# Nine steps of a batch planned together in a fused token-embedding, attention, product-key-memory and expert kernel, with another order of ready pieces

## The edit

All nine steps of a batch (and, ahead of the loop, the steps -3 to 0 together) go to `plan` in one call, with the dependences between chains of different steps given by name; GpSimd's fetches become pieces of their own in place of a fixed landing time. Among pieces that can begin within 0.1 us of the earliest, the new `plan` takes on TensorE first whatever is no `lookup` piece (those are known by their estimate of 0.95 us), then on all engines the shorter piece, and only then the one with the longer chain behind it. Many estimates of durations are lower or otherwise changed. The instructions themselves, their buffers and semaphores stay as they are; only their order in each engine's program differs.

```diff
-def ops(at=0, **us):
-
-    return at, tuple(us.items())
-
-
-LANDING = 22
-TOP16 = ops(dve=5.0)
-SELECT = [ops(pe=2, dve=1.5), ops(act=1.5), ops(pe=2, act=1.7), ops(pe=2, dve=4.8), ops(pe=0.3, act=0.4),
-          ops(pe=0.9, act=0.7), ops(pe=1.8, act=1.1)] + [ops(dve=0.1, pe=0.05)] + TOP_STAGES * [TOP16] \
-    + [ops(dve=4.2), ops(dve=4.8), ops(dve=6), ops(dve=6), ops(dve=5)] \
-    + [ops(dve=2.8), ops(dve=2.4), ops(dve=4.5)] + [ops(dve=0.7, act=0.5), ops(dve=0.8)]
+def ops(**us):
+
+    return tuple(us.items())
+
+
+TOP16 = ops(dve=4.1)
+SELECT = [ops(pe=2, dve=1.45), ops(act=1.5), ops(pe=1.2, act=1.7), ops(pe=2.1, dve=3.5), ops(pe=0.2, act=0.35),
+          ops(pe=0.9, act=0.65), ops(pe=1.8, act=1.05), ops(dve=0.1, pe=0.05)] + TOP_STAGES * [TOP16] \
+    + [ops(dve=3.1), ops(dve=4.7), ops(dve=4.6), ops(dve=4.4), ops(dve=4), ops(dve=2.7), ops(dve=2.4), ops(dve=3.9)] \
+    + [ops(dve=0.7, act=0.4), ops(dve=0.8)]
 SELECT_PSUM = 7
-
+MARKED = 8 + TOP_STAGES
...
-GATHER = [stage for g in range(SPARSE) for stage in (ops(LANDING * g, act=2.6), ops(act=2.6), ops(dve_=3))]
-LOOKUP = [ops(pe=0.9, act=0.8), ops(dve=0.8, act=0.7), ops(dve=2)] + [
+    return [ops(act=2.4, pe=2, dve=1.45)] + SELECT[1:] if i == 0 else SELECT
+
+
+FETCH = SPARSE * [ops(pool=20)]
+GATHER = SPARSE * [ops(act=2.5), ops(act=2.5), ops(dve_=2.95)]
+LOOKUP = [ops(pe=0.5, act=0.6), ops(dve=0.7, act=0.6), ops(dve=1.4)] + [
     stage for n in range(DENSE * CHUNKS) for stage in (
-        ops(pe=0.95, act_=0.75), ops(pe=0.95) if n % (CHUNKS // HALVES) else ops(pe=0.95, dve_=0.8))] \
-    + [ops(pe=0.95), ops(act=1.6)]
-FRONT = [ops(pe=0.3, act=0.4), ops(pe=0.3, dve=4.4), ops(pe=0.3, act=0.4), ops(pe=0.8, act=0.8), ops(pe=0.1)]
+        ops(pe=0.95, act_=0.65), ops(pe=0.95) if n % (CHUNKS // HALVES) else ops(pe=0.95, dve_=0.75))] \
+    + [ops(pe=0.95), ops(act=1.3)]
+FRONT = [ops(pe=0.2, act=0.3), ops(pe=0.3, dve=3.1), ops(pe=0.2, act=0.3), ops(pe=0.7, act=0.7), ops(pe=0.05)]
+
+
+def lengths(n):
+
+    return 0.16 * -(-n // 4) + 0.107 * n, 0.5 + 0.106 * n, 0.25 + 0.125 * n
...
     nodes, ends = [], [{} for _ in chains]
     for n, (_, after, times) in enumerate(chains):
         before, beside, own = None, {}, {}
-        for k, (first, stage) in enumerate(times):
+        for k, stage in enumerate(times):
             needs = [x for x in (before, beside.pop(k - 2, None)) if x is not None]
-            if k in after:
-                needs.append(after[k])
+            needs += [y for y in after if y[0] == k]
             for e, us in stage:
                 side, e = e.endswith('_'), e.rstrip('_')
                 x = len(nodes)
-                nodes.append((n, k, e, us, first, needs + [y for y in [own.get(e)] if y is not None]))
+                nodes.append((n, k, e, us, needs + [y for y in [own.get(e)] if y is not None]))
                 own[e] = x
                 if side:
                     beside[k] = x
                 else:
                     before, needs = x, [x]
-            ends[n][k] = before
-    nodes = [(n, k, e, us, first, [ends[y[0]][y[1]] if isinstance(y, tuple) else y for y in needs])
-             for n, k, e, us, first, needs in nodes]
+            ends[n][k] = [x]
+        ends[n][None] = list(own.values())
+    nodes = [(n, k, e, us, [x for y in needs for x in (ends[y[1]][y[2]] if isinstance(y, tuple) else [y])])
+             for n, k, e, us, needs in nodes]
     follow = collections.defaultdict(list)
     for x, node in enumerate(nodes):
-        for y in node[5]:
+        for y in node[4]:
             follow[y].append(x)
-
-    def length(x):
-        if x not in known:
-            known[x] = nodes[x][3] + HANDOVER + max((length(y) for y in follow[x]), default=0)
-        return known[x]
-
-    known = {}
-    for x in reversed(range(len(nodes))):
-        length(x)
+    waits = [len(node[4]) for node in nodes]
+    line = [x for x in range(len(nodes)) if waits[x] == 0]
+    for x in line:
+        for y in follow[x]:
+            waits[y] -= 1
+            if waits[y] == 0:
+                line.append(y)
+    assert len(line) == len(nodes)
+    rest = {}
+    for x in reversed(line):
+        rest[x] = nodes[x][3] + HANDOVER + max((rest[y] for y in follow[x]), default=0)
     free, done, made = collections.Counter(), {}, collections.defaultdict(list)
-    todo = set(range(len(nodes)))
-    heads = {(n, e): [x for x in range(len(nodes)) if nodes[x][0] == n and nodes[x][2] == e]
-             for n in range(len(chains)) for e in ENGINES}
-    while todo:
-        ahead = []
-        for line in heads.values():
-            if line and all(y in done for y in nodes[line[0]][5]):
-                n, k, e, us, first, needs = nodes[line[0]]
-                ahead.append((max([first, free[e]] + [done[y] for y in needs]), line[0]))
-        soon = min(ahead)[0]
-        begin, x = max((c for c in ahead if c[0] <= soon + SLACK), key=lambda c: known[c[1]])
-        n, k, e, us, _, _ = nodes[x]
-        heads[n, e].pop(0)
+    waits = [len(node[4]) for node in nodes]
+    ready = {x: 0.0 for x in range(len(nodes)) if waits[x] == 0}
+    while ready:
+        soon = min(max(t, free[nodes[x][2]]) for x, t in ready.items())
+        x = max((x for x, t in ready.items() if max(t, free[nodes[x][2]]) <= soon + SLACK), key=lambda x: (nodes[x][2] == 'pe' and nodes[x][3] != 0.95, -nodes[x][3], rest[x]))
+        n, k, e, us, _ = nodes[x]
         made[e].append((n, k))
-        free[e] = begin + us
-        done[x] = begin + us + HANDOVER
-        todo.remove(x)
+        free[e] = max(ready.pop(x), free[e]) + us
+        done[x] = free[e] + HANDOVER
+        for y in follow[x]:
+            waits[y] -= 1
+            if waits[y] == 0:
+                ready[y] = max(done[z] for z in nodes[y][4])
     return made, max(free.values())
...
-    def step(b, s, last=False):
-
-        def at(chain, k):
-            return chain(b + 1, k - NT) if k >= NT else chain(b, k)
-
-        def there(k):
-            return not last or k < NT
-
-        chains = []
-        if there(s):
-            chains.append((at(heads, s), {}, heads_stages(s % NT + 1)))
-        if there(s + 1):
-            chains.append((at(gather, s + 1), {2: (0, 0)} if there(s) else {}, GATHER))
-            chains.append((at(lookup, s + 1), {len(LOOKUP) - 1: (0, 0)} if there(s) else {}, LOOKUP))
-        if there(s + LEAD):
-            chains.append((at(select, s + LEAD), {}, select_stages((s + LEAD) % NT)))
-        late, times = [], []
-        if not last and s in FRONT_TILES:
-            late += [front(b + 1, i) for i in FRONT_TILES[s]]
-            times += FRONT * len(late)
-        if s > 0:
-            late.append(tail(b, s - 1))
-            times += tail_stages(s)
-        if late:
-            chains.append((chain_of(*late), {0: (len(chains) - 1, SELECT_PSUM)} if there(s + LEAD) else {}, times))
-        run(name, *chains)
+    def steps(b, which, last=False):
+
+        made = {}
+
+        def add(kind, t, chain, times, *after):
+            made[kind, t] = chain, after, times
+
+        def at(chain, t):
+            return chain(b + 1, t - NT) if t >= NT else chain(b, t)
+
+        for s in which:
+            t = s + LEAD
+            if not last or t < NT:
+                add('select', t, at(select, t), select_stages(t % NT), (0, ('select', t - 1), None),
+                    (0, ('late', s - 1), None), (MARKED, ('gather', t - KEPT), None),
+                    (MARKED, ('lookup', t - KEPT), None))
+            t = s + 1
+            if t >= 0 and (not last or t < NT):
+                add('fetch', t, iter(FETCH), FETCH, (0, ('fetch', t - 1), None), (0, ('select', t), None),
+                    *((g, ('gather', t - (g < RING)), 3 * ((g - RING) % SPARSE) + 2) for g in range(SPARSE)))
+                add('gather', t, at(gather, t), GATHER, (0, ('gather', t - 1), None), (2, ('heads', t - 1), 0),
+                    *((3 * g, ('fetch', t), g) for g in range(SPARSE)))
+                add('lookup', t, at(lookup, t), LOOKUP, (0, ('lookup', t - 1), None), (0, ('select', t), None),
+                    (len(LOOKUP) - 1, ('heads', t - 1), 0))
+            t = s
+            if t >= 0 and (not last or t < NT):
+                add('heads', t, at(heads, t), heads_stages(t % NT + 1), (0, ('heads', t - 1), None),
+                    (0, ('gather', t), None), (0, ('lookup', t), None))
+            late, times = [], []
+            if not last and s in FRONT_TILES:
+                late += [front(b + 1, i) for i in FRONT_TILES[s]]
+                times += FRONT * len(late)
+            if s > 0:
+                late.append(tail(b, s - 1))
+                times += tail_stages(s)
+            if late:
+                add('late', s, chain_of(*late), times, (0, ('late', s - 1), None), (0, ('select', s + LEAD), SELECT_PSUM),
+                    (len(times) - len(tail_stages(s)), ('heads', s - 1), None))
+        spot = {key: n for n, key in enumerate(made)}
```

(53 more changed lines are left out.)

## What the kernel has to compute

```python
h = _L0_tok_ref(x, L0_tok_W, L0_tok_b, L0_tok_pos_embed)
h = jnp.concatenate([h, _L0_txt_ref(x_txt, L0_txt_ple_table, 3, 64)], axis=1)
h = h + _L0_attn_ref(_layernorm(h), L0_attn_Wq, L0_attn_Wk, L0_attn_Wv)   # full attention, 1 head
h = h + _L0_ffn_ref(_layernorm(h), ...)                                   # product-key memory
h = h + _L1_attn_ref(_layernorm(h), ...)                                  # causal attention, 1 head
h = h + _L1_ffn_ref(_layernorm(h), ...)                                   # 8 experts, top 2
...
def _L0_ffn_ref(x, Wq_pk, pk_keys, Wq, keys_table, values_table, Wo):
    q = (x @ Wq).reshape(b, n, HEADS, DIM) * DIM ** (-0.5)                # 8 heads of 64
    kv_scores, indices = _pk(x, Wq_pk, pk_keys)       # top 16 of 64 keys, twice, then top 16 of the sums
    ind = indices + offsets[None, None, :, None]      # 16 of 4096 slots for each token and head
    k = jnp.einsum('bnhk,bnhkd->bnhd', kv_scores, keys_table[ind])
    v = jnp.einsum('bnhk,bnhkd->bnhd', kv_scores, values_table[ind])
    # causal attention over the 8 heads, then
    return out @ Wo
```

## Baseline

| | us |
|---|---|
| time, median of 3 runs | 5447.2 |
| lowest and highest run | 5445.15, 5457.14 |
| profiled execution's own time | 5433.11 |
| its span in the trace | 5431.1 |
| TensorE matmul busy (PE) | 4288.0, 79% of the span |
| VectorE busy (DVE) | 3330.4, 61% |
| GpSimd busy (POOL) | 3012.6, 55% |
| ScalarE busy (ACT) | 2413.8, 44% |
| mean granted TensorE clock | 0.784 |

### One profiled run, no edit

One profiled execution on the slowest core, in us unless ns is written; L12 is line 12 of the kernel. 1 busy time (PEld: TensorE's weight loads), 2 busy tenths in 40 slices (PEclk: granted clock), 3 DMA queues, 4 the chain that ended last, 5 costly groups with the idle time before them and its releaser, 6 DMA issues. The chain is left out here.

```text
span 5431.1 us, 103637 instructions
## 1 busy us (share of the span) xinstructions
PE 4288.0 (79%) x31740; PEld 3609.1 (66%) x31740; DVE 3330.4 (61%) x13439; ACT 2413.8 (44%) x6341; POOL 3012.6 (55%) x2902
## 2 busy tenths in 40 slices
PE   3447788888887778888988678888888788888986
PEld 2446666777776666767777566677777666777774
DVE  3666666666666666666565666666666666666331
ACT  1224444554444444455444444445444444444541
POOL 1655655566555555566646665656655466666700
PEclk9667787887897788788777778788778777788875
DMA  1223322333322332233333232233332233333410
GB/s 25 76 62 84 85 83 77 85 87 82 85 83 80 84 83 83 78 88 83 84 77 83 79 84 80 79 84 91 81 80 79 79 88 86 88 88 91 104 41 1
DMA packets 262032, 426.45 MB, mean 79 GB/s; under 512 B 103904, under 2 KB 104480, under 8 KB 261472
## 3 DMA queue, kind: packets, MB, share of 16 engines
q1 hardware_dynamic: 164000, 229.42, 14.6%
q0 software_dynamic: 92288, 189.06, 14.4%
q10 hardware_dynamic: 5184, 1.18, 0.1%
HBM read 418.23 MB, written 1.18 MB: 77 GB/s over the span
## 5 line engine op out<-in xcount | busy, mean ns | idle before, releaser
L623 POOL DMA_INDIRECT rows<-kv_table,row_i x2880 | 2993.5, 1039 | 2152.9 <-POOLq L621 1309.1
L1035 ACT ACTIVATE weight<-lifted_ps 128x512 f32<-128x512 f32 x864 | 514.7, 596 | 1464.4 <-ACTq L1034 1455.9
L784 PE MATMUL lifted_ps<-part,spread 128*128 128x128 bf16 x10368 | 1017.7, 240 | 164.5 <-PEq L779 130.1
L761 PE MATMUL found_ps<-table,weight 128*128 128x128 f32 x6912 | 1104.2, 310 | 11.9 <-PEq L756 11.5
L784 PEld LDWEIGHTS lifted_ps<-part,spread 128*128 128x128 bf16 x10368 | 851.7, 110 | 225.4 <-issue 200.5
L761 PEld LDWEIGHTS found_ps<-table,weight 128*128 128x128 f32 x6912 | 982.7, 219 | 26.5 <-issue 18.9
L1014 ACT ACTIVATE rows<-rows,row_w 128x128 f32<-128x128 f32 x2880 | 874.3, 391 | 138.1 <-ACTq L1011 134.6
L786 PE MATMUL lifted_ps<-barred,closed 128*128 128x128 bf16 x3456 | 827.5, 239 | 0.0
L1366 DVE TENSOR_TENSOR rows<-rows 128x1024 f32<-128x1024 f32 x540 | 421.0, 780 | 262.8 <-DVEq L1362 209.2
L651 PE MATMUL heads_ps<-kT,qmT 64*128 64x512 f32 (+3 forms) x960 | 495.1, 632 | 71.3 <-PEq L670 49.2
L675 PE MATMUL heads_ps<-vm,heads_probsT 128*128 128x64 f32 x2880 | 454.7, 316 | 54.6 <-PEq L824 46.2
(11 more groups left out here) (207 smaller groups left out, 5615.7 us busy)
## 6 DMA issues: line engine op xcount, KB each, us to landing
table<-slots SPq DMA_DIRECT2D x864, 256.0 KB
rows<-kv_table,row_i POOLq DMA_INDIRECT x2880
out<-outt ACTq DMA_DIRECT2D x36, 32.0 KB
patch<-x_in SPq DMA_DIRECT2D x64, 16.0 KB
w_s<-w SPq DMA_DIRECT2D x2, 256.0 KB, 4.3
posb<-pos SPq DMA_DIRECT2D x1, 256.0 KB, 2.9
b_s<-b SPq DMA_DIRECT2D x1, 256.0 KB, 5.0
keys_bd<-keysT SPq DMA_DIRECT2D x16, 8.0 KB, 1.7
```

The lines of the kernel that those rows point to most:

```text
L623: pool.indirect_dma_start(out=rows[:, q % RING, r, :], out_offset=None, in_=kv_table, in_offset=bass.IndirectOffsetOnAxis(ap=row_i[:, i % ...
L761: last = mm(found[:, g * P:(g + 1) * P], weight[:, n % 2, m * P:(m + 1) * P], table[:, n % STREAM, m * P:(m + 1) * P], start=(c + m == 0), ...
L784: mm(o, s, part[:, w, g * P:(g + 1) * P], start=(w == 0), stop=False)
L1035: nc.scalar.activation(weight[:, n % 2, :], lifted[:], ACT.Exp).then_inc(weight_ready, 1)
```

## On the chip

New time over old: 0.9729, so faster.

The change makes the kernel faster: 5305.56 us (median of 5286.38 to 5319.26) against 5452.17 us for the kernel before, run beside it. The ratio is 0.9729, with a 95% interval of 0.9694 to 0.9765, so 2.7% or some 147 us less.

What follows compares the result with a forecast made beforehand. TensorE was taken to bound the kernel, busy for 4288.0 of 5431.1 us. From 5447 us, 230 of idle time were taken and nothing added for the clock: 5217, say 5215 us, with 4980 to 5430 as range.

Steps and rivals of the forecast that it cites:

- the term of idle time: On TensorE, idle for 1143 us: planning nine steps together was to win 230 us from that idle time.
- the term that was left at zero: TensorE's clock: the prediction added nothing for a change in it.
- the mechanism: On TensorE, lookups of a later tile yield to other pieces and fill gaps while chains through VectorE and ScalarE advance.
- the strongest way to a slower kernel: VectorE's long `select` pieces yield, so chosen rows, fetches and heads come late: about 5550 us; slower given 0.18.
- the share of the best stretch: TensorE 91% busy throughout would save 135 us a batch, 540 over four; somewhat under half, 230 us, was counted.

## Afterwards

### Why the prediction was right in direction and too large in size

What gives the gain. The kernel became 2.7% faster (5305.56 us against 5452.17) because TensorE did the same work in 144.2 us less busy time, more of it at the full clock, while its idle time hardly moved (1143.1 us before, 1165.7 after). Two parts of the change share the gain about evenly. With the steps planned singly and the longest chain first, as before the change, so that only the new estimates, the named dependences, GpSimd's fetches as pieces and a lead-in laid out as one plan remain, it took 5382.26 us (1.2% less than before). One plan a batch together with the new order rule gives the other 77 us. Neither of these two does it alone: with step plans and the new order rule the kernel took 5378.97 us, no better than 5382.26, and with one plan a batch and the longest chain first it took 5500.93, slower than before the change.

Right: that TensorE, the busiest engine, is where time is to be won, that its order can be bettered by planning over step borders, and that the time falls within 4980 to 5430 us. With all 36 steps in one plan the time went on to 5189.17 us, and there lookups (the search of the whole table on TensorE) do fill waits: in the step ahead of the first border between batches 411 of their matmuls run in place of 163.

Wrong, the term of idle time. The prediction took 230 us from TensorE's idle time and added nothing for the clock. Idle time did not fall. Busy time fell by 144.2 us with the same matmuls, as the granted clock rose from 0.784 to 0.812 in the mean and the first attention's scores, for example, took 631 ns in place of 784. The clock accounts for the whole fall: TensorE was busy for 1858.4 us at the lower level before and 1557.0 after, and with that time counted half the work is 3358.8 and 3365.3 us. So the term for idle time measured about 23 us of loss, and the term that was left at zero measured 144 us (together the 122 us between the two traced executions; the medians lie 147 apart). What in the new order raises the clock was not put apart by a run. With one plan a batch and the longest chain first, TensorE's busy time was as low (4151.3 us), but idle time was 1353.0, and the kernel was slower. A low busy time is thus no gain by itself.

Wrong in the main, the mechanism. The prediction had lookups that stand back fill the gaps while other chains advance. In one plan a batch with the lookups held back on TensorE but the longest chain first otherwise, the kernel took 5514.32 us: nothing was won by it. Of the joint plans that ran, only the one with shorter pieces first paid. Without that, in the wait that was read, VectorE ran pieces of `select` (first attention and top 16) and a sum of gathered rows for 11 us ahead of a row maximum of 0.96 us, and TensorE waited 13.39 us for what comes of it. That VectorE is where shorter first counts most is argued from such waits, not shown by a run. The prediction named just this yielding of VectorE's long pieces as the strongest way to a slower kernel, about 5550 us; in one plan a batch the runs show the opposite, that the longest chain first costs. What the lookup rule adds to shorter first was not tried.

Each engine takes its instructions in program order here. The Trainium skill's page "PSUM — Partial Sum Buffer", section "Engine vs sequencer instructions", says that the queues of ScalarE and VectorE are strictly first in, first out, and that matmuls start and complete in program order. The trace agrees: in that 13.39 us wait no other matmul ran, and VectorE kept the row maximum behind the earlier pieces of its program.

Too much counted on, the share of the best stretch. The prediction took somewhat under half of what a 91% busy TensorE would save. A plan ends at each batch's border, and the next plan's lookups stand behind it: in the last step ahead of the first border TensorE was busy for 54.37 of 103 us at a clock of 0.61, against 79.87 of 96 us at 0.75 with one plan for all batches. Without the three borders the kernel took 5189.17 us, and with the loop written out but the borders kept 5306.29, so the three borders together take back 117 us. The forecast of 5215 us is near the time without borders, but for other reasons: there too idle time fell only to 5193.6 - 4090.2 = 1103.4 us, 40 below that of before, while busy time fell by 198.

Open: how the 1.2% divides among estimates, dependences, fetch pieces and lead-in. The trace of the kernel with these alone puts 29 us of its 42 us shorter span ahead of the second batch's heads of tile 1, and 13 us behind it.

### What to carry to other kernels

When engines run fixed programs, look for the border at which a plan ends as much as for the plan itself: nothing of the next plan can fill the last waits of this one, and the three borders here cost 117 us. In a joint plan, the longest remaining chain is a poor rule among ready pieces: a short piece that another engine waits for then sits behind long ones, and short first in its place was worth 209 us here (5514.32 against 5305.56). And forecast TensorE's busy time apart from its idle time, since a new order can move either: read the mean time of one and the same matmul group before and after, and split the busy time by the clock's level, as a mean over the span mixes in the idle stretches.

### What the runs showed of the hardware that was not expected

Order alone moved the busy time of the same 31740 matmuls from 4288.0 us to 4143.8 without a fall of idle time (and to 4090.2 with one plan, where idle time fell by 40): the mean granted clock went from 0.784 to 0.812 (0.816). Longest chain first in one plan a batch had as little busy time, 4151.3 us, at a mean clock of 0.783, because its low clock lay in the idle time: 1610.9 us of the busy time were at the lower level, against 1858.4 before. With the time at the lower level counted half, TensorE's busy time came to 3345.8 to 3371.4 us in all eight traces.

Writing the loop over the batches out, which replaces addresses from a register by fixed ones and makes the program longer, did not change the time beyond the spread of the runs (5306.29, from 5286.61 to 5362.36, against 5305.56 us).
